# Products with V in pairs of steps, two steps behind their scores, in a transformer layer on eight cores

## The diff under test

The product of two steps is issued together, on every second step, two steps behind the scores of the later one; the turned maxima go one step later, and the events of BETWEEN are moved, mostly by one or two steps. One step is added at the end of the loop.

```diff
-PVLAG = 1
+PVLAG = 2
...
     9: [("values", 3)],
-    18: [("turn_o", 0), ("divide", 0)],
-    26: [("turn_o", 1), ("divide", 1)],
+    19: [("turn_o", 0), ("divide", 0)],
     24: [("output_weights",)],
-    29: [("turn_o", 2), ("divide", 2)],
-    31: [("turn_att", 0, 0), ("turn_att", 0, 1)],
-    32: [("split_att", 0, 1)],
-    33: [("out_proj", 0, 0), ("out_proj", 0, 1), ("turn_o", 3)],
+    27: [("turn_o", 1), ("divide", 1)],
+    31: [("turn_o", 2), ("divide", 2)],
+    33: [("turn_att", 0, 0), ("turn_att", 0, 1), ("split_att", 0, 1), ("turn_o", 3)],
     34: [("divide", 3)],
-    35: [("stats", 0), ("apply", 0), ("turn_att", 1, 0)],
-    36: [("split_att", 1, 0), ("turn_x1", 0), ("split_x1", 0)],
-    37: [("turn_o", 4), ("out_proj", 1, 0)],
-    38: [("divide", 4)],
+    35: [("out_proj", 0, 0), ("out_proj", 0, 1), ("turn_att", 1, 0)],
+    36: [("stats", 0), ("split_att", 1, 0)],
+    37: [("apply", 0), ("turn_x1", 0), ("split_x1", 0)],
+    39: [("turn_o", 4), ("out_proj", 1, 0)],
+    40: [("divide", 4)],
...
-        if 0 <= a - PVLAG < RM_STEPS:
-            order.append(("product", a - PVLAG))
+        if 0 <= a - PVLAG < RM_STEPS and (a - PVLAG) % 2:
+            order += [("product", a - PVLAG - 1), ("product", a - PVLAG)]
             if (a - PVLAG) % STEPS_U == STEPS_U - 1:
                 order.append(("copy_o", (a - PVLAG) // STEPS_U))
-        if s > STEPS_U and s % STEPS_U == 0 and s <= RM_STEPS:
+        if s > STEPS_U + 1 and s % STEPS_U == 1 and s <= RM_STEPS + 1:
             order.append(("turn_max", s // STEPS_U - 1))
```

## What the kernel has to compute

```python
s = einsum('bhtd,bhsd->bhts', q, k) / sqrt(16)      # q, k, v = x @ Wq.T, x @ Wk.T, x @ Wv.T
e = exp(s - max(s))                                  # the maximum over the keys
out = (einsum('bhts,bhsd->bhtd', e, v) / (sum(e) + 1e-8)) @ Wo.T + bo
x = layernorm(x + out)
h = silu(x @ wg.T) * (x @ wu.T)                      # integer weights times 1/127
x = layernorm(x + h @ wd.T)
```

## Baseline

| | before |
|---|---|
| time, median of 3 runs | 103.0 us (102.76 to 104.41) |
| the profiled execution | 103.38 us |
| span of its slowest core | 101.6 us |
| TensorE (PE) busy | 92.4 us (91%) |
| VectorE (DVE) busy | 69.8 us (69%) |
| ScalarE (ACT) busy | 60.8 us (60%) |
| GpSimd (POOL) busy | 38.9 us (38%) |

### Profiler output for the unedited kernel

The page is one execution under the profiler, slowest core; times in us unless marked ns, Lnnn a source line. Parts: engine busy times, 40 slices in busy tenths (PEclk is TensorE's granted clock), DMA queues, the critical chain, the costliest instruction groups (busy, mean ns, idle before and its releaser), DMA issues.

```text
span 101.6 us, 2032 instructions; the slowest of 8 cores (99.1 to 101.6 us)
## 1 busy us (share of the span) xinstructions
PE 92.4 (91%) x743; PEld 59.5 (59%) x743; DVE 69.8 (69%) x139; ACT 60.8 (60%) x121; POOL 38.9 (38%) x77
## 2 busy tenths in 40 slices
PE   5958999999999999999999999899999998999900
PEld 2305566465875454645456454564657996999900
DVE  5118477869759898999987893273503778866890
ACT  5014664663679989699896977757884624464000
POOL 2623977119960122150703406203000080676760
PEclk9999999999999999999999999999999999999995
DMA  0899690323994106050260700000000000000006
GB/s 9 108 302 266 204 299 7 73 57 57 168 173 100 26 3 155 16 142 17 57 110 8 147 3 6 3 0 0 0 0 6 0 0 0 6 0 0 0 10 197
DMA packets 5801, 6.94 MB, mean 68 GB/s; under 512 B 896, under 2 KB 4416, under 8 KB 5792
## 3 DMA queue, kind: packets, MB, share of 16 engines
q0 software_dynamic: 3200, 3.15, 15.0%
q1 hardware_dynamic: 2160, 3.15, 12.1%
q10 hardware_dynamic: 432, 0.52, 3.0%
HBM read 4.59 MB, written 0.52 MB: 50 GB/s over the span
## 4 chain that ended last, share of the span: by engine, by line
PE 73%; DVE 10%; DMA 6%; issue 3%; POOL 2%; ACT 1%; POOLq 1%
PE pv_ps L908 14%; PE rm_ps L852 10%; DMA x_in<-xT 6%; PE fi_ps L989 6%; PE sc_ps L891 5%; PE sc_ps L989 3%; DVE negmax L649 3%; PE sc_ps L770 3%; PE rm_ps L1013 3%; PE rm_ps L925 2%; PE fi_ps L816 2%; PE rm_ps L989 2%; PE sc_ps L779 2%; PE fi_ps L953 2%; PE fi_ps L852 2%
## 5 line engine op out<-in xcount | busy, mean ns | idle before, releaser
L649 DVE TENSOR_REDUCE negmax<-rm_ps 128x1 f32<-128x512 f32 x55 | 35.1, 685 | 5.4 <-PE rm_ps L852 5.2
L574 ACT ACTIVATE e<-sc_ps 128x512 f32<-128x512 f32 x43 | 24.3, 592 | 6.6 <-PE sc_ps L891 4.0
L908 PE MATMUL pv_ps<-e,v 128*32 128x256 f32 x256 | 20.4, 391 | 0.3 <-ACT oT L582 0.3
L852 PE MATMUL rm_ps<-qk 48*128 48x512 f32 x55 | 19.4, 455 | 0.2 <-DVE negmax L649 0.2
L891 PE MATMUL sc_ps<-qk 50*128 50x256 f32 x86 | 17.7, 313 | 0.0
L519 POOL TENSOR_TENSOR hl<-wvo_in,hh 128x512 fp32r<-128x512 f32 x6 | 7.8, 1296 | 16.3 <-ACT hh L526 16.3
L852 PEld LDWEIGHTS rm_ps<-qk 48*128 48x128 f32 x55 | 8.8, 184 | 8.2 <-issue 5.4
L891 PEld LDWEIGHTS sc_ps<-qk 50*128 50x128 f32 x86 | 12.1, 185 | 1.3 <-issue 0.7
L574 ACT ACTIVATE e<-fi_ps 128x512 f32<-128x512 f32 x16 | 9.5, 593 | 2.3 <-PE fi_ps L891 2.0
L908 PEld LDWEIGHTS pv_ps<-e,v 128*32 128x32 f32 x256 | 5.0, 108 | 4.9 <-ACT e L574 0.6
L891 PE MATMUL fi_ps<-qk 50*128 50x256 f32 x32 | 7.2, 305 | 0.0
(11 more groups left out here) (199 smaller groups left out, 193.1 us busy)
## 6 DMA issues: line engine op xcount, KB each, us to landing
qk<-parts SPq DMA_DIRECT2D x13, 64.0 KB, 2.6
wgT<-wg POOLq DMA_DIRECT2D x2, 384.0 KB, 3.7
wuT<-wu POOLq DMA_DIRECT2D x2, 384.0 KB, 4.0
wdT<-wd POOLq DMA_DIRECT2D x2, 384.0 KB, 4.1
qk<-parts POOLq DMA_DIRECT2D x11, 64.0 KB, 3.6
wvo_in<-wvo SPq DMA_DIRECT2D x2, 256.0 KB, 7.2
xb<-x_tok SPq DMA_DIRECT2D x1, 512.0 KB, 8.9
wqk_in<-wqk SPq DMA_DIRECT2D x2, 128.0 KB, 6.2
```

The lines of the kernel that those rows point to most:

```text
L574: nc.scalar.activation(flat(e[:, a % RING, 2 * b:2 * b + 2, :]), score_bank(2 * a + b), ACT.Exp, scale=DH ** -0.5).then_inc(exp_done, 1)
L649: nc.vector.tensor_reduce(negmax[:, u % 2, t, j:j + 1], rm_bank(event), AX.X, ALU.max, negate=True).then_inc(rm_free, 1)
L852: mm(rm_bank(event), qs[rows_of(group, KQ), slot, t * P:(t + 1) * P], ks[rows_of(group, KQ), slot, :], start=True, stop=True).then_inc(rm_ ...
L908: last = mm(pv_ps[VC * j:VC * (j + 1), 0:TH], v1[:, kt, 4 * quad + j, :], e[:, a % RING, j, :], start=(kt == 0), stop=(kt == TT - 1), tile ...
```

## Forecast, written ahead of the run

The prediction took TensorE, VectorE and ScalarE to share the bound in attention. Gains of 0.8 us while maxima last and 1.0 and 0.5 us behind them, less 0.6 us for normalization, gave 1.7 us less: 101.3 us, range 99.6 to 103.2.

## Timing with the edit

The edit cost 4.4% of the run time.

The changed kernel is slower: 108.64 us median (107.56 to 109.67, 4 runs) against 103.11 us (102.76 to 104.41, 4 runs); the ratio is 1.0438, with a 95% interval of 1.0378 to 1.0498. The medians hold executions in which part of the chip ran slower; the ratio leaves these out.

What follows compares the result with a forecast made beforehand.

Steps and rivals of the forecast that it cites:

- Fewer returns from narrow to wide tiles: TensorE in attention: returns from narrow product tiles to wide ones halve from 32 to 16, removing 3.2 us of its time.
- 0.8 us of that: While row maxima last: of 2.2 us from eleven returns saved before step 33, only 0.8 us counted as gained.
- this danger: While maxima last: VectorE is nearly full and bunched products make the banks of scores and maxima run dry or full.
- 1.5 us are gained: Behind the last maximum: five returns saved, 1.0 us, and the 0.48 us wait for the copied output gone.
- 0.6 us lost to x1: Normalization behind the first output product: one and a half steps of work to hide under, 0.6 us more allowed.
- the wait of a product for the copied output: Behind the last maximum: this 0.48 us wait goes, since a step without products now lies between.
- The way to the other side: Turned maxima's transfer has three steps instead of four; TensorE waits 0.6 us in seven units, 1.3 us for x1: near 105 us.
- A chance of 0.12 for slower: Whole kernel: chance 0.12 for slower by over 2%, beside 0.47 for faster by over 2% and 0.41 for within 2%.
- The shared bound: Attention, four steps of a unit: VectorE needs 5.5 us, TensorE 5.0 us and ScalarE some 5.2 us.

## Review

### Why the prediction was wrong

The loss has two large parts. The larger is the new places of the late chain (turned outputs, turned attention, output product, normalization). The stretch between the last row maximum and the last product grew from 15.4 to 18.2 us, 2.8 us of the 3.8 us by which the stages grew; with that chain alone taken back, and pairs and late turned maxima kept, the stretch is 15.95 us, and the ratio to the kernel before falls from 1.0438 to 1.0297, a third of the loss. The other part is the pairs themselves: they lengthen the stretch in which maxima are found by 1.1 us. Step by step, from the kernel before, by the sum of three stretches on the median core (us: from the first to the last row maximum, from there to the last product, and the tail behind that):

| what is added | maxima | behind the maxima | tail | sum | ratio of the times |
|---|---|---|---|---|---|
| kernel before | 47.40 | 15.40 | 25.35 | 88.15 | 1 |
| products two steps behind, what hangs on them one step later | 47.55 | 15.70 | 25.70 | 88.95 | 1.0066 |
| products in pairs | 48.65 | 16.00 | 25.05 | 89.70 | 1.0206 |
| the late chain at its new places | 48.20 | 17.80 | 25.20 | 91.20 | 1.0373 |
| turned maxima one step later (the changed kernel) | 48.60 | 18.20 | 25.15 | 91.95 | 1.0438 |

Without the tail, which spreads by 0.9 us over the cores of one kernel, the pairs add 1.40 us and the late chain 1.35 us, so in this order they weigh the same. Taken back alone, the late chain gives more: with single products and all the moves kept the ratio is still 1.0382, against 1.0297, though each of these ratios is uncertain by about 0.01. The parts thus do not add up in any order. The 3.8 us leave some 0.7 us of the 4.5 us that the ratio means (0.0438 x 103.1 us); the stretches begin at a core's first maximum, and what its start adds to the slowest core is not in them.

- **Fewer returns from narrow to wide tiles save 0.2 us each.** Right as a saving of TensorE: sixteen products took 1.00 us in one piece, where eight took 0.57 us, and the first wide product behind either took 0.3 to 0.4 us and one further on 0.1 us. The Trainium skill says under "TensorEngine Tiling (Array Packing)", section Key Properties, that a change of the tiling mode drains the engine. The trace agrees, with 0.32 us against 0.11 us for the first and the second row-max product behind eight products, but it does not single out the tiles: the first score behind the full-width turning of attention took 0.31 us too, in the kernel with products two steps behind and in pairs. Products and turnings are in float32, scores and row maxima in float32r, and no run parts the width from the format.
- **0.8 us of that is gained while maxima last.** Wrong in sign: this stretch grew by 1.2 us. The pairs by themselves cost 1.1 us there. On the slowest core ScalarE waited for scores for 3.9 us between 28 and 63 us before the change, for 4.3 us with products two steps behind, in waits of up to 0.7 us, and for 5.7 us with pairs as well, in waits of up to 1.5 us: scores come in bursts. The prediction had named this danger and then counted a gain against it. How the wait arises in detail stays open: with each pair issued ahead of its step's second scores the stretch was 49.9 us and not shorter, and a fourth bank of scores was not tried.
- **Behind the last maximum 1.5 us are gained, and 0.6 us lost to x1.** This is the step that failed most: the stretch lost 2.8 us. Three things were left out or too small. First, the lag and the pairs move work into this stretch: by the order of the events the products of twelve steps stand behind the last row-max product and not of ten, 16 matmuls more, which take 1.00 us in one piece; the two kernels that add only these lengthen the stretch by 0.3 us each. Second, the normalization is less hidden than allowed for. The wait for x1 itself grew only from 0.56 to 0.90 us; but from the end of the output product to x1 TensorE also waited 0.72 us for an exponential, where it waited 0.19 us before, so that the waits under the normalization's 3.3 us grew from 0.75 to 1.62 us. Third, the wait of a product for the copied output went, as counted, but the turned output, now in the same step, waits 0.51 us for that copy, and the copies of output, maxima and attention (0.48, 0.36 and 0.60 us) stand together on ScalarE ahead of the next exponential, for which TensorE then waits another 0.72 us. The output product moved alone to the step without products, away from the pair, gives 1.1 us of the stretch back (17.1 us); the whole chain moved gives 2.25 us. The events of the remaining 1.15 us were not moved one by one; the copies that stand together are a candidate. The waits for exponentials, 2.3 us in this stretch, are not by themselves the loss: with single products and all moves kept they were gone on the slowest core, x1 was waited for 1.3 us, and the stretch was still 17.4 us.
- **The way to the other side, waits for late turned maxima of 0.6 us in each of seven units and 1.3 us for x1.** The direction came about and the price did not come from there. The late turned maxima cost 0.75 us in all, against the 4.2 us of seven such waits; waits of the scores for their transfer were seen, 0.53 us in one place of the kernel with single products. The wait for x1 grew by 0.34 us.
- **A chance of 0.12 for slower.** It rested on one rival, the late transfer with the wait for x1. Before the change VectorE was busy for 91% of the time between 30 and 60 us and ScalarE for 86%, and the engines pass work on through three or four banks; with so little slack a regrouping is a risk. The shared bound was the prediction's first sentence, and it did not enter the chances.

### What to carry to other kernels

When three engines share the bound and hand work to each other through a few banks, time saved on one is not gained unless the others are still fed evenly: count how long the feeder is away, here 1.00 us of products and 1.63 us of output product in a row, against how much work the banks hold. Place long foreign blocks on steps of their own and not behind each other; here that gave 1.1 us. Read the chain before blaming a wait: 5.3 us of waits for exponentials went with the pairs, and other waits took most of their place. To find which move costs, cut the trace by the starts of two tiles on each core; the two stretches up to the last product repeated here within 0.1 to 0.7 us over most cores of a kernel, where the spans of these cores lay 1.7 to 3.9 us apart. They come from one execution of each kernel.

### What the runs showed that was not expected

The cores do not begin together: in the profiled executions the first reduction to a maximum started between 11.0 and 15.3 us, with the same work ahead of it in every kernel, and one late core set the time (106.1 us beside seven cores of 102.2 to 103.4 us in the kernel with the output product one step earlier). The traces show why: the input x lands late on that core. These are the first operation on x there and on the core beside it:

```profile
7.95 0.43 DVE L628 CAST xh<-x_in 128x512 fp32r<-128x512 f32 x1 [4.94 <-DMA x_in<-xT]
```

```profile
5.16 0.43 DVE L628 CAST xh<-x_in 128x512 fp32r<-128x512 f32 x1 [2.15 <-DMA x_in<-xT]
```

TensorE stood idle for 2.59 us ahead of its first product with x on the late core, and its granted clock was then 0.50 from 9.5 to 11.5 us, the lower level of 1.2 GHz, where the other core had 1.00 from 5 to 15 us. In eight of the ten profiled executions the slowest core is the one on which this operation came last, and in the other two it came second to last. So the time of the slowest core holds the luck of the first transfers, which the change does not touch. From the first maximum on the cores took nearly the same time: in the kernel before the maxima needed 47.3 to 47.5 us on all eight.
